# A fused two-layer transformer kernel: later transposes for the last linear map, and the closing norms applied by ScalarE

**Profiler page.** One profiled execution on the slowest core, in us unless ns is written; L12 is line 12 of the kernel. 1 busy time (PEld: TensorE's weight loads), 2 busy tenths in 40 slices (PEclk: granted clock), 3 DMA queues, 4 the chain that ended last, 5 costly groups with the idle time before them and its releaser, 6 DMA issues. The chain is left out here.

```text
span 933.2 us, 13674 instructions
## 1 busy us (share of the span) xinstructions
PE 845.3 (91%) x4816; PEld 700.9 (75%) x4816; DVE 718.8 (77%) x996; ACT 438.6 (47%) x1096; POOL 389.1 (42%) x268
## 2 busy tenths in 40 slices
PE   4688989897899999999988999999979969998895
PEld 4467767675688888888876888888867858887784
DVE  5878888886674455644479888888898989888778
ACT  3698989896433336333454333333534313433310
POOL 1344544454030000000327656666775746665713
PEclk9899999998999999999999999999999999999998
DMA  8000000000133332433213333332203232331002
GB/s 285 24 23 2 24 1 0 0 2 1 57 101 101 101 101 85 136 118 101 90 68 112 113 113 114 112 112 101 99 28 112 113 113 113 113 113 57 0 1 91
DMA packets 19871, 73.60 MB, mean 79 GB/s; under 512 B 3824, under 2 KB 3824, under 8 KB 15856
## 3 DMA queue, kind: packets, MB, share of 16 engines
q1 hardware_dynamic: 19824, 72.99, 22.5%
HBM read 70.88 MB, written 2.10 MB: 78 GB/s over the span
## 5 line engine op out<-in xcount | busy, mean ns | idle before, releaser
L425 POOL TENSOR_TENSOR a_p<-a_p,a_rinv 128x1024 f32<-128x1024 f32 x64 | 94.6, 1499 | 124.1 <-DVE a_rinv L594 124.1
L177 POOL TENSOR_TENSOR a_wq0l<-a_q_raw,a_wq0h 128x768 fp32r<-128x768 f32 x32 | 62.8, 1973 | 140.2 <-ACT a_wq0h L149 140.2
L464 ACT ACTIVATE a_p<-a_sc,a_nmax 128x256 f32<-128x256 f32 (+1 forms) x256 | 112.9, 448 | 14.9 <-DVE a_nmax L588 13.7
L1050 DVE SCALAR_TENSOR_TENSOR f_gated<-f_th,banks 128x512 f32<-128x512 f32 x28 | 19.2, 687 | 91.3 <-ACT f_th L960 91.3
L177 POOL TENSOR_TENSOR a_wq1l<-a_q_raw,a_wq1h 128x768 fp32r<-128x768 f32 x32 | 63.1, 1985 | 53.8 <-ACT a_wq1h L149 53.8
L1502 DVE TENSOR_TENSOR early<-banks,early 128x1536 f32<-128x1536 f32 (+2 forms) x48 | 58.5, 1219 | 18.8 <-PE banks L270 17.0
L960 ACT ACTIVATE f_th<-banks 128x512 f32<-128x512 f32 x28 | 16.7, 598 | 111.3 <-PE banks L270 111.3
L916 POOL TENSOR_TENSOR f_ln_rstd<-f_ln_ve,mhalf 128x2 f32<-128x2 f32 x4 | 2.8, 696 | 143.7 <-DVE f_ln_ve L215 143.7
L750 PE MATMUL a_ps_t<-ident,a_p 128*128 128x128 f32 x384 | 56.5, 285 | 3.8 <-ACT a_pt_k L489 3.8
L1509 DVE TENSOR_REDUCE a_sc<-early 128x12 f32<-128x1536 f32 (+2 forms) x48 | 58.1, 1211 | 0.6
L1372 ACT ACTIVATE a_oth<-banks 128x512 fp32r<-128x512 f32 x48 | 28.8, 600 | 62.4 <-PE banks L1784 62.2
(11 more groups left out here) (320 smaller groups left out, 2885.0 us busy)
## 6 DMA issues: line engine op xcount, KB each, us to landing
a_q_raw<-wqkv SPq DMA_DIRECT2D x15, 1536.0 KB, 6.3
a_p_raw<-wproj SPq DMA_DIRECT2D x16, 1024.0 KB, 4.8
gu_raw<-ffn SPq DMA_DIRECT2D x28, 512.0 KB, 3.9
early<-ffn SPq DMA_DIRECT2D x28, 256.0 KB, 2.6
a_xs<-hidden SPq DMA_DIRECT2D x4, 512.0 KB, 3.4
x<-hidden SPq DMA_DIRECT2D x1, 2048.0 KB, 13.9
out<-x SPq DMA_DIRECT2D x8, 256.0 KB, 2.0
a_q_raw<-wqkv SPq DMA_DIRECT2D x4, 384.0 KB, 3.2
```

Of the source, the lines that this page charges most:

```text
L177: self.nc.gpsimd.tensor_tensor(self.wq2[e][1][:, kc, :], self.q_raw[:, kc, :], self.wq2[e][0][:, kc, :].bitcast(F32), ALU.subtract).then_i ...
L425: nc.gpsimd.tensor_tensor(p[:, c % 2, :, :], p[:, c % 2, :, :], spread(rinv[:, c % 2, t, :], 2, p.shape[-1]), ALU.mult).then_inc(done, 1)
L464: last = nc.scalar.activation(p[:, c % 2, j, :], s[:, c % 2, j, :], ACT.Exp, bias=nmax[:, c % 2, j:j + 1], accum_out=rsum[:, c % 2, t, j:j ...
```

**Starting point.**

| what | value |
|---|---|
| median of 3 runs | 938.72 us (938.36 to 939.6) |
| profiled execution's own time | 934.98 us |
| its span in the trace | 933.2 us |
| PE busy | 845.3 us, 91% |
| DVE busy | 718.8 us, 77% |
| ACT busy | 438.6 us, 47% |
| POOL (GpSimd) busy | 389.1 us, 42% |

**Task.**

```python
def layernorm(x):                      # over the last axis, eps 1e-5
    return (x - mean(x)) / sqrt(var(x) + eps)

def block_linear(x, w_latent, dec_w, dec_b, bias):
    w = (w_latent @ dec_w.T + dec_b).reshape(64, 64, 8, 8).transpose(0, 2, 1, 3).reshape(512, 512)
    return einsum('bsi,oi->bso', x, w) + bias

x = hidden                             # (4, 256, 512), float32
x = layernorm(x + attention0(x))       # 32 heads, causal, alibi
x = layernorm(x + gated_ffn(x))        # RMS norm, 1792 inner columns
x = layernorm(x + attention1(x))       # tokens.reshape: the "sequence" of this attention is the axis of length 4
x = layernorm(x + block_linear(x))     # the stretch that the change acts on, with the end of attention1
```

**Patch.** In steps 14 and 15 PE now runs the output products of tiles 0 and 1 before the first transpose of half 0's tiles, and that of tile 2 before the second. ACT makes the exponential before the high part of the second tile, and DVE makes the low part of the first tile after the softmax's subtraction and that of the second after the first weighted values. At the end the norm of every tile (four in half 1, then all eight) is applied by ACT as scale times x plus shift; DVE delivers minus the mean and the variance, and GpSimd makes the power and then the shift (minus mean times rstd), each set in temporaries of its own. PE's transposes of tiles 4 to 7 stand together after `last_product(2)`.

```diff
 "ve": x[:, 16:18], "nmean": x[:, 18:20], "rstd": x[:, 24:26], "shift": x[:, 28:30]}
...
+def norm_statistics_negated(nc, own, tmp, sums, var_ready):
+    n = len(sums)
+    for t, x in enumerate(sums):
+        own.step(nc.vector.bn_stats(tmp["stats"][:, t, :], x))
+    own.settle()
+    for t in range(n):
+        own.step(nc.vector.bn_aggr(tmp["mv"][:, t, :], tmp["stats"][:, t, :]))
+    own.settle()
+    nc.vector.tensor_scalar_mul(tmp["nmean"][:, 0:n], tmp["mv"][:, 0:n, 0], -1.0).then_inc(var_ready, 1)
+    nc.vector.tensor_scalar_add(tmp["ve"][:, 0:n], tmp["mv"][:, 0:n, 1], LN_EPS).then_inc(var_ready, 1)
...
+        NORMS = [[(1, 1), (1, 2)], [(1, 0), (1, 3)]] + [[LAST[k] for k in group] for group in GROUPS]
...
 # GpSimd
+            def shift(i):
+                tmp, n = last_tmp[i], len(NORMS[i])
+                pool.wait_ge(lv_sb, 2 * i + 2)
+                nc.gpsimd.tensor_tensor(tmp["rstd"][:, 0:n], tmp["ve"][:, 0:n], sh.mhalf[:].broadcast_to([P, n]),
+                                        ALU.pow).then_inc(lp_sb, 1)
+                pool.wait_ge(lp_sb, i + 1)
+                nc.gpsimd.tensor_tensor(tmp["shift"][:, 0:n], tmp["nmean"][:, 0:n], tmp["rstd"][:, 0:n],
+                                        ALU.mult).then_inc(ls_sb, 1)
...
-            for i in range(2):
-                power(i + 3, pair_tmp[i], 2)
-            power(5, group_tmp(0), 2)
-            for k in (4, 5):
+            for i in range(3):
+                shift(i)
+            for k in range(4, len(LAST)):
                 add_bias(k)
-            power(6, group_tmp(1), 2)
-            for k in (6, 7):
-                add_bias(k)
-            power(7, group_tmp(2), 2)
-            power(8, group_tmp(3), 1)
-            power(9, group_tmp(4), 1)
+            for i in range(3, len(NORMS)):
+                shift(i)
 # ACT
+            def scaled(i, done):
+                act.wait_ge(ls_sb, i + 1)
+                tmp = last_tmp[i]
+                for t, (half, s) in enumerate(NORMS[i]):
+                    nc.scalar.activation(tile(half, s), tile(half, s), ACT.Identity, scale=tmp["rstd"][:, t:t + 1],
+                                         bias=tmp["shift"][:, t:t + 1]).then_inc(done, 1)
...
-                for k in last:
-                    last_x_high(k)
+                if last:
+                    last_x_high(last[0])
...
                 nc.scalar.activation(ex[:], shifted[:], ACT.Exp, scale=SCALE1).then_inc(ex_sb, 1)
+                if last:
+                    last_x_high(last[1])
...
             first_sum(1)
+            scaled(0, xn_sb)
+            scaled(1, xn_sb)
             for k in range(4, len(LAST)):
                 last_x_high(k)
+            for i in range(2, len(NORMS)):
+                scaled(i, out_sb)
 # DVE, work()
-                    if last and i == 1:
-                        last_x_low(last[0])
...
                 nc.vector.tensor_tensor(shifted[:], sc[:], spread(mx[:], 2, S), ALU.subtract).then_inc(sh_sb, 1)
+                if last:
+                    last_x_low(last[0])
...
-                if last:
-                    last_x_low(last[1])
                 dve.wait_ge(pr_sb, n + 1)
                 weighted(o[:], e, 1, 1).then_inc(o_sb, 1)
+                if last:
+                    last_x_low(last[1])
...
 # DVE, last_tiles() as it is now
                 dve.wait_ge(y0_sb, 2)
                 add_first(1, 1)
                 add_first(1, 2)
                 dve.wait_ge(res_sb, T + 2)
                 statistics(0)
                 last_sum(0)
                 add_first(1, 3)
                 dve.wait_ge(res_sb, T + 3)
                 statistics(1)
                 last_sum(1)
                 group_statistics(0)
                 last_sum(2)
                 for k in range(4, len(LAST)):
                     last_x_low(k)
                 last_sum(3)
                 group_statistics(1)
                 last_sum(4)
                 last_sum(5)
                 group_statistics(2)
                 last_sum(6)
                 group_statistics(3)
                 last_sum(7)
                 group_statistics(4)
 # PE, work()
                 elif last:
+                    output(n - 1, 1 - e, half_before, (0, 1))
                     last_transposed(last[0])
-                    output(n - 1, 1 - e, half_before, (0, 1))
+                    output(n - 1, 1 - e, half_before, (2,))
                     last_transposed(last[1])
-                    output(n - 1, 1 - e, half_before, (2, 3))
+                    output(n - 1, 1 - e, half_before, (3,))
 # PE, after step 15
             last_product(1)
-            for k in (4, 5):
-                last_transposed(k)
             last_product(2)
-            for k in (6, 7):
+            for k in range(4, len(LAST)):
                 last_transposed(k)
             for k in range(3, len(LAST)):
                 last_product(k)
```

More of the change, by code:

```diff
@@ L189, in norm_temps_in @@
     return {"stats": x[:, 0:12].rearrange("p (t n) -> p t n", t=2), "mv": x[:, 12:16].rearrange("p (t n) -> p t n", t=2),
-            "ve": x[:, 16:18], "rstd": x[:, 24:26]}
+            "ve": x[:, 16:18], "nmean": x[:, 18:20], "rstd": x[:, 24:26], "shift": x[:, 28:30]}
 def mean_squares(nc, own, tmp, tiles, ready):
@@ L1201, in attention1 @@
         xn_sb = sem("xn_sb")
-        pair_tmp = [tmp] + [norm_temps_in(sh.latdec[:, 32 * i:32 * i + 32]) for i in range(2)]
+        pair_tmp = [tmp, norm_temps_in(sh.latdec[:, 0:32])]
+        last_tmp = [norm_temps_in(sh.latdec[:, 32 * i:32 * i + 32]) for i in range(1, 8)]
+        lv_sb, lp_sb, ls_sb = sem("lv_sb"), sem("lp_sb"), sem("ls_sb")
         block = ctx.enter_context(nc.Block())
@@ L1231, in last_tile @@
             return tile(*LAST[k])
-        def group_tmp(i):
-            return pair_tmp[(i + 2) % 3]
+        NORMS = [[(1, 1), (1, 2)], [(1, 0), (1, 3)]] + [[LAST[k] for k in group] for group in GROUPS]
         def tile(half, s):
@@ L1601, in work @@
                     x_low(1, (2, 1, 3))
+                dve.wait_ge(pr_sb, n + 1)
+                weighted(o[:], e, 1, 1).then_inc(o_sb, 1)
                 if last:
                     last_x_low(last[1])
-                dve.wait_ge(pr_sb, n + 1)
-                weighted(o[:], e, 1, 1).then_inc(o_sb, 1)
                 weighted(prod[:, 0:2, :, :], e, 2, 2).then_inc(part_sb, 1)
@@ L1627, in last_sum @@
                 nc.vector.tensor_tensor(last_tile(k), last_bank(k), last_tile(k), ALU.add).then_inc(lin_sb, 1)
[L1629 to L1643, removed]
+            def statistics(i):
+                norm_statistics_negated(nc, own, last_tmp[i], [tile(half, s) for half, s in NORMS[i]], lv_sb)
+            def group_statistics(i):
+                dve.wait_ge(lin_sb, GROUPS[i][-1] + 1)
+                statistics(i + 2)
@@ L1645, in last_tiles @@
             def last_tiles():
                 dve.wait_ge(y0_sb, 2)
[L1648 to L1657, removed]
@@ L1658, in last_tiles @@
-                last_x_low(4)
-                last_x_low(5)
+                add_first(1, 1)
+                add_first(1, 2)
+                dve.wait_ge(res_sb, T + 2)
+                statistics(0)
+                last_sum(0)
+                add_first(1, 3)
+                dve.wait_ge(res_sb, T + 3)
+                statistics(1)
                 last_sum(1)
-                last_statistics(0)
+                group_statistics(0)
                 last_sum(2)
-                last_outputs(0)
@@ L1664, in last_tiles @@
-                last_x_low(6)
-                last_x_low(7)
+                for k in range(4, len(LAST)):
+                    last_x_low(k)
                 last_sum(3)
-                last_statistics(1)
-                last_outputs(1)
+                group_statistics(1)
                 last_sum(4)
                 last_sum(5)
-                last_statistics(2)
+                group_statistics(2)
                 last_sum(6)
-                last_outputs(2)
-                last_statistics(3)
+                group_statistics(3)
@@ L1675, in last_tiles @@
                 last_sum(7)
-                last_statistics(4)
-                last_outputs(3)
-                last_outputs(4)
+                group_statistics(4)
             token_differences(0, (1,))
```

**Effect.** Run time went down by 1.0%.

| | kernel before | changed kernel |
|---|---|---|
| median | 939.0 us (4 runs, 938.36 to 939.6) | 929.37 us (4 runs, 928.88 to 930.68) |
| ratio | | 0.990, 95% interval 0.9883 to 0.9917 |
| profiled execution | 934.98 us, span 933.2 | 928.88 us, span 927.1 |

The change takes 9.6 us off, and the forecast was 929.5 us. The two traces differ by only 6.1 us in span, though, and not in the way that the forecast laid out. In 18 more runs on another occasion the kernel before took 934.89 to 939.4 us, so its profiled execution was at the low end.

The account below looks back on a forecast made before the run. The prediction took the last 90 us as bound by PE except at three places. Steps 4.8 us, end 4.0 us and slower matmuls about 0.4 us made 9.2 us less: 929.5 us, range 926.0 to 933.0.

Parts of the forecast that it names:

- the end: Closing norms: twelve scalings leave DVE, the last sum can follow the last matmul; 926.8 us against 930.83, 4.0 us less.
- the steps: Steps 14 and 15: both PE waits before half 0's transposes go and weighted values come earlier; together 4.8 us.
- PE's clock: PE's slower matmuls behind the second gap: about 0.4 us gained.
- Step 14: PE's 2.99 us wait before half 0's first transpose goes, 0.8 us returns at the second; gain 2.2 us.
- Step 15: DVE no longer waits 2.36 us for ACT's exponential; weighted values, releasing PE's last transposes, come some 2.6 us earlier.
- The chain from the sum's start to the norm's end: After the last matmul: sum, statistics, small operations, power, GpSimd's product, ACT and handoffs, from 922.2 to 926.8 us.
- The forecast's way to slower: All four transposes wait as before and DVE-GpSimd-ACT delays half 1's by over 4.0 us: about 941 us; slower 0.03.

**Why the prediction came out right, and where its sum did not.**

**The cause of the gain.** The kernel went from 939.0 to 929.37 us for two separate reasons. The closing norms, moved from DVE to ACT, are the larger: with them alone the kernel took 933.09 us against 937.99 us, 4.9 us less, and in each trace with them the last norm ends 3.74 us after the last matmul, where it was 8.70 us. The new order of steps 14 and 15 is the smaller: alone it took 934.84 us, 3.15 us less, because PE's waits of 2.99 and 2.61 us ahead of the transposes go and shorter ones for DVE come. The forecast was 929.5 us by 4.0 us at the end, 4.8 us in the steps and 0.4 us from PE's clock. That it came within 0.2 us was luck: the end gave 0.9 us more than its term and the steps, with the clock, 2.0 us less than theirs, and the measured 9.6 us is 1.6 us more than the two halves measured apart (8.05 us), of which the kernel before's own difference between two occasions (939.0 and 937.99 us) is 1.0.

**Step 14: right.** The prediction said that PE's wait of 2.99 us ahead of the first transpose goes and that about 0.8 us comes back ahead of the second, where PE waits for DVE's low copy. The trace has 0.88 us there, and the products of step 15 start 2.15 us earlier (859.28 us before, 857.13 after; forecast: 2.2).

**Step 15: this is the step that failed.** The prediction said that DVE, freed from 2.36 us of waiting for the exponential, would release PE's last transposes a further 2.6 us earlier, 4.8 us in all. It moved the work and kept its durations. DVE's weighted values did start 6.3 us earlier, but now they ran almost wholly alongside GpSimd's four bias additions: 3.39 + 2.28 + 1.64 = 7.31 us, where the same operations took 4.80 us in the kernel before and take 1.81 + 1.21 + 0.69 = 3.71 us beside no such addition. So they ended only 2.7 us earlier (888.89 us in place of 891.58). PE waited 2.06 and 1.02 us for them, and its granted clock fell behind these waits (0.73 between 890 and 895 us): the next eight matmuls took 3.40 us (889.46 to 892.86), where the same eight took 1.93 us before. With the additions held back until DVE was done, and nothing else altered, the changed kernel took 924.15 us, 5.2 us less by the medians, 4.4 by the ratios to the kernel before, and by two traces the last matmul starts 5.1 us earlier. Before the change the collision cost less, since PE was then busy for longer and waited only 0.29 and 1.51 us for the weighted values in two traces: holding the additions back there gave 935.73 us, not clearly less than 938.0 us. So the 5.2 us for the two steps and the clock measured 3.15 us, and 5.8 us where the additions were late in both orders. The prediction also put nothing for a wait on the low copy in step 15; it was 0.66 us.

**The end: right, and worth more.** The prediction took 4.0 us, for twelve scalings off DVE and a longer chain through GpSimd and ACT. It was 4.96 us by the traces. That the last sum could follow the last matmul was right: it starts 0.1 us behind it, where it was 5.4 us. The chain from the sum's start to the norm's end was sized at 4.6 us and took 3.63 us: GpSimd's extra product takes 0.19 us where 0.7 was taken, and the power 0.55 us where 0.8 was; ACT's scaling takes 0.81 us where 0.6 was taken.

**PE's clock: the term that was too small, and that came back elsewhere.** The prediction gave 0.4 us to PE's slow matmuls behind the second wait. In the very trace that it read, PE needed 5.34 us from the first to the second transpose in step 15, against 3.98 us for the same work in step 14, where the granted clock stayed at 1.00: 1.4 us. But the changed kernel has a fall of its own, the 1.5 us behind the new waits in step 15, so nothing of this term was left. With it PE's account between the two profiled executions closes. Gained: 2.99 - 0.88 = 2.11 us in step 14, 2.61 us for the second wait and 1.36 us for the slow matmuls behind it. Lost: 0.66 us for the low copy, 2.06 + 1.02 - 0.29 = 2.79 us for the weighted values and 1.47 us for the new fall. That leaves 1.16 us, and counted from the same transpose ahead of step 14 the last matmul starts 1.17 us earlier.

**Why the timed runs show more than those two traces.** There are three traces with the old order of the steps and the additions where they were, two of the kernel before and one with only the new end. They differ by 2.6 us from step 14 to the last matmul. The first wait, 2.99 us in each, was followed by a fall of the clock in two of them, the second wait, 2.61 us in each, also in two, so that the three had one, one and two falls; and in the second trace of the kernel before, PE waited 1.51 us for the weighted values where it waited 0.29 in the first. The first trace, from which the forecast was read, is the shortest of the three, and against all three the new order gives 1.2 to 3.8 us, with the timed 3.15 us between them. Which of these differences makes up how much of the timed gain is not shown, as timed runs leave no rows.

**The forecast's way to slower did not come.** It needed PE to wait at all four transposes as long as before, and half 1's transposes to be held up by the chain DVE, GpSimd, ACT. In the changed kernel PE stands 0.88 us ahead of one of the four and not at all ahead of half 1's: the product of tile 2 fills the time.

**What to carry to other kernels.**

When work is moved earlier on one engine, look at what the other engines do in the stretch where it lands, and redo its durations: here DVE work that takes 3.7 us alone, and took 4.8 us where it stood, took 7.3 us because it landed on GpSimd additions that could as well have come later. Take the durations from a place in the same trace where the operation runs alone, and from one where it doesn't, and ask which of the two the new place is like. And a short wait on PE is worth more than its length where the granted clock falls behind it, which a single trace may or may not show: compare the same matmuls behind a wait and elsewhere in the trace, look at several traces, and at where the profiled execution stands in the spread of the timed ones. A new wait can bring back the fall that the old one has lost.

**What the runs showed of the hardware.**

- In step 15 VectorE's operations with two inputs in SBUF and GpSimd's bias additions, which read SBUF too, held each other up. Four additions of 128x512 on GpSimd took 5.06 us with no such operation beside them, and 6.54, 7.54 and 8.91 us with them. DVE's 128x1024 addition took 1.21 us alone and 2.28 us beside them; a DVE subtraction with one of its inputs in PSUM took 0.68 us in both places.
- A wait of PE of the same length (2.99 us) was followed by a fall of the granted clock, from the level of 2.4 GHz to that of 1.2 GHz, in three traces and not in a fourth: the windows from 845 to 865 us show 0.91, 0.83 and 0.91, and 1.00 in the fourth, and from 850 to 855 us of the new end alone it was 0.50. The wait of 2.61 us was followed by a fall in two traces of the four. At the lower level 128x512 matmuls start 0.43 us apart, at the higher 0.23 us, and such falls cost 1.4 to 1.6 us each, the longest 2.7 us. All four traces with the new order, where PE waited 0.88 us at most in that stretch, show 1.00 from 845 to 865 us.
- ACT's scale-and-shift of a 128x512 tile in SBUF with both factors from SBUF took 0.81 us, its plain copy of such a tile from PSUM 0.60 us. A GpSimd product of one or two columns took 0.19 to 0.20 us, its power 0.55 us for one column and 0.70 for two; in the kernel before, one power of a single column took 0.79 us, while DVE scaled a tile beside it. Whether the scaling was the cause was not tried.
- Two executions of the same kernel differed by 2.1 us before they reached step 14, in code that no experiment touched. What this comes from was not tried.
